# Attention scores of both heads from 64-row operands, engine order by query tile, and the MoE down product by token

**Profiler page.** How to read it: one execution, slowest core, us unless ns; L and a number is a source line. 1 busy time by engine, 2 the same in 40 slices (tenths; PEclk the granted TensorE clock), 3 DMA queues, 4 the chain that set the end, 5 groups by cost and what they waited for, 6 DMA issues and landing times.

```text
span 772.2 us, 15054 instructions
## 1 busy us (share of the span) xinstructions
PE 740.7 (96%) x5636; PEld 585.7 (76%) x5636; DVE 524.8 (68%) x1296; ACT 503.2 (65%) x966; POOL 72.0 (9%) x134
## 2 busy tenths in 40 slices
PE   7899999999999999999999999989999999999995
PEld 4677778877887887788788778868776776666663
DVE  5557666486666657666766765676559868877764
ACT  2576697678758777976877697669825554444432
POOL 1001000000100010001101000011001111010001
PEclk9999999999999999999999999999999999999998
DMA  5906004202500330150024006200053254444550
GB/s 152 261 22 145 1 2 115 50 2 49 130 2 2 81 85 5 30 137 28 3 55 110 2 12 141 96 15 14 1 111 76 51 139 97 98 102 106 124 126 27
DMA packets 29352, 54.09 MB, mean 70 GB/s; under 512 B 4192, under 2 KB 4832, under 8 KB 29280
## 3 DMA queue, kind: packets, MB, share of 16 engines
q1 hardware_dynamic: 29280, 53.13, 28.3%
HBM read 25.59 MB, written 2.36 MB: 36 GB/s over the span
## 4 chain that ended last, share of the span: by engine, by line
PE 84%; ACT 6%; DVE 4%; issue 3%; DMA 1%; POOL 1%; SPq 0%; DVEq 0%; POOLq 0%; ACTq 0%
PE sc L375 13%; PE sc L534 12%; PE ob L558 8%; PE mcb L458 8%; PE ob L387 7%; PE tb L398 7%; PE tb L387 7%; PE ob L398 6%; PE mcb L452 6%; PE mab L419 3%; ACT prob L616 3%; PE mcb L440 2%; PE mab L423 1%; ACT pt L608 1%; PE mcb L445 1%
## 5 line engine op out<-in xcount | busy, mean ns | idle before, releaser
L784 DVE TENSOR_REDUCE nmax<-sc 128x1 f32<-128x1024 f32 x128 | 155.7, 1218 | 124.9 <-PE sc L375 119.1
L616 ACT ACTIVATE prob<-sc,nmax 128x1024 f32<-128x1024 f32 x128 | 144.6, 1129 | 15.9 <-DVE nmax L784 15.9
L375 PE MATMUL sc<-kst,qst 128*128 128x512 f32 x496 | 146.3, 417 | 0.0
L608 ACT COPY pt<-ob 128x512 f32<-128x512 f32 x128 | 76.1, 594 | 63.3 <-PE ob L387 62.7
L534 PE MATMUL sc<-kst,qst 128*128 128x512 f32 x256 | 104.6, 490 | 0.0
L375 PEld LDWEIGHTS sc<-kst,qst 128*128 128x128 f32 x496 | 84.6, 191 | 11.0
L387 PE MATMUL ob<-ident,prob 128*128 128x128 f32 x512 | 79.8, 279 | 8.4 <-ACT att L622 4.6
L387 PE MATMUL tb<-ident,prob 128*128 128x128 f32 x512 | 80.0, 279 | 6.0 <-ACT prob L616 3.0
L608 ACT COPY pt<-tb 128x512 f32<-128x512 f32 x128 | 75.9, 593 | 14.7 <-PE tb L387 14.7
L534 PEld LDWEIGHTS sc<-kst,qst 128*128 128x128 f32 x256 | 48.0, 188 | 35.2 <-issue 29.5
L387 PEld LDWEIGHTS ob<-ident,prob 128*128 128x128 f32 x512 | 57.0, 141 | 21.6 <-ACT prob L616 8.0
(11 more groups left out here) (130 smaller groups left out, 1086.5 us busy)
## 6 DMA issues: line engine op xcount, KB each, us to landing
qst<-parts SPq DMA_DIRECT2D x56, 256.0 KB, 4.7
kst<-parts SPq DMA_DIRECT2D x64, 128.0 KB, 2.3
wb<-wrow SPq DMA_DIRECT2D x32, 256.0 KB, 4.8
prob<-wrow SPq DMA_DIRECT2D x32, 256.0 KB, 6.7
xn<-x_in SPq DMA_DIRECT2D x8, 256.0 KB, 6.6
out<-pt SPq DMA_DIRECT2D x8, 256.0 KB, 6.8
x<-x_in SPq DMA_DIRECT2D x3, 512.0 KB, 6.7
cw<-c_w SPq DMA_DIRECT2D x2, 515.0 KB, 5.0
```

The lines of the kernel that those rows point to most:

```text
L375: last = nc.tensor.matmul(sc[h][:, kh * HALF:(kh + 1) * HALF], qst[par][h][:, low, qt * P:(qt + 1) * P], kst[par][h][:, kh * HALF:(kh + 1) ...
L608: nc.scalar.copy(ptile(n, u // HEADS)[:, h, 4 * fill:4 * fill + 4, :], pvbank(k)[:].rearrange("p (k c) -> p k c", c=P)).then_inc(pv_draine ...
L616: nc.scalar.activation(prob[h][:], sc[h][:], ACT.Exp, bias=nmax[:, u % 4:u % 4 + 1], accum_out=rowsum[:, par, u:u + 1]).then_inc(exp_done, 1)
L784: nc.vector.tensor_reduce(nmax[:, u % 4:u % 4 + 1], sc[h][:], AX.X, ALU.max, negate=True).then_inc(max_done, 1)
```

**Starting point.**

| what | value |
| --- | --- |
| median time of 3 runs | 773.59 us (772.1 to 776.04) |
| the profiled execution, its time | 774.02 us |
| its span | 772.2 us, granted TensorE clock 0.993 of full |
| TensorE busy | 740.7 us, 96% of the span |
| VectorE / ScalarE busy | 524.8 us / 503.2 us |
| TensorE on the chain that ended last | 84% |
| TensorE busy from 0 to 45 us | 37.4 us |
| TensorE busy from 45 to 572 us (blocks 1 to 7 and the end of 0) | 513.3 us |
| TensorE busy from 572 to 765 us (MoE) | 190.0 us |
| row maximum on VectorE, mean of 128 | 1218 ns |
| exponential on ScalarE, mean of 128 | 1129 ns |
| copy of transposed probabilities, mean of 256 | 594 ns |
| score matmuls over 128 rows | 146.3 us for 496 |
| down product of the expert pairs (wide) | 65.9 us for 128 passes |
| second MLP product, 128 columns each | 60.5 us for 512 passes |
| transposes back of the MoE output | 4.8 us for 32 |

**Computes.**

```python
def layer(x):                                    # x: [4, 1024, 128]
    xl = ln(x, ln1_g, ln1_b)
    q, k, v = xl @ wq + bq, xl @ wk + bk, xl @ wv + bv      # 2 heads of 64
    q, k = rotary(q) / 8, rotary(k)
    probs = softmax(einsum('bqhd,bkhd->bhqk', q, k))
    x = x + einsum('bhqk,bkhd->bqhd', probs, v) @ wo
    h = ln(x, ln2_g, ln2_b) @ w1 + b1                       # 512 wide
    return x + (h * sigmoid(1.702 * h)) @ w2

x = layernorm(x + layer(layer(x)))
scores = sigmoid(x @ gate_w.T)                   # 16 experts
idx = top_k(scores + gate_b, 4)
comb = 2.5 * scores[idx] / sum(scores[idx])      # scattered to [tokens, 16]
for e in range(16):
    y += comb[:, e] * ((silu(x @ w1[e].T) * (x @ w3[e].T)) @ w2[e].T)
y += shared_expert(x)
out = layernorm(x + y)
```

**Patch.**

- The parts of q and k are kept as the projections leave them, both heads on 128 partitions, in two buffers for each parity of the block. There are no stacking DMAs. All 64 query tiles take their scores from 12 matmuls over 64 rows, alternating between the heads.
- TensorE computes the scores of both heads of the next query tile ahead of the transposes of the second unit of a tile, and the product with v moves from even to odd units. ScalarE copies both fills of a unit, then takes the exponential of the next tile's first head; that of its second head comes at the end of the odd unit. VectorE's maxima follow the same order. The fill numbers change with it.
- In the MoE part the down product takes the hidden values as the stationary operand and the weights as the moving one, so that its output has tokens on the partitions, in two alternating banks. The copy of its sum and the transposes back are gone, and the last tile's norm and store are done in two halves.
- The warm-up matmuls at the start of the kernel are placed and counted anew.

```diff
 def t_fill(n, u, half):
-    return BLOCK_FILLS * n + 2 * u + half + (u + 1) // 2 - (1 if (n, u) > (0, 0) else 0)
+    return BLOCK_FILLS * n + 5 * (u // 2) + 2 * (u % 2) + half - (1 if (n, u // 2) > (0, 0) else 0)
...
-    return BLOCK_FILLS * BLOCKS - 1 if n * TILES + t == PV_TILES - 1 else BLOCK_FILLS * n + 5 * (t + 1) + 1
+    return BLOCK_FILLS * BLOCKS - 1 if n * TILES + t == PV_TILES - 1 else BLOCK_FILLS * n + 5 * (t + 1) + 3
...
-        parts = [sb(f"parts{i}", [P, 2, HALF], F32R) for i in range(2)]
-        qst = [[sb(f"qst{p}{h}", [P, 2, SEQ], F32R) for h in range(HEADS)] for p in range(2)]
-        kst = [[sb(f"kst{p}{h}", [P, SEQ], F32R) for h in range(HEADS)] for p in range(2)]
+        xlow = [sb(f"xlow{i}", [P, HALF], F32R) for i in range(2)]
+        qk = [[sb(f"qk{p}{i}", [P, 2, SEQ], F32R) for i in range(2)] for p in range(2)]
+        w13x = [sb(f"w13x{i}", [P, SEQ], F32R) for i in range(2)]
...
+        def qk_part(par, i, low):
+            return qk[par][1 - i // 2][:, low, i % 2 * HALF:(i % 2 + 1) * HALF]
...
-            def stack(n, par, i):
-                sp.wait_ge(lo_done, QK * n + i + 1)
-                after(sp, scores_ready, UNITS * (n - 1))
-                for h in range(HEADS):
-                    for low in range(2):
...
-                        sp.dma_start(dst.bitcast(F32), src.bitcast(F32)).then_inc(stacked[i], 16)
...
-            def scores(n, par, u):
-                for low in range(2):
-                    for kh in range(2):
-                        last = nc.tensor.matmul(sc[h][:, kh * HALF:(kh + 1) * HALF], qst[par][h][:, low, qt * P:(qt + 1) * P],
-                                                kst[par][h][:, kh * HALF:(kh + 1) * HALF], start=low == 0, stop=low == 1)
-                last.then_inc(scores_ready, 1)
+            def scores(n, par, t):
+                if t == 0:
+                    pe.wait_ge(lo_done, QK * n + 3)
+                if t == TILES // 2:
+                    pe.wait_ge(lo_done, QK * (n + 1))
+                after(pe, exp_done, UNITS * n + HEADS * t)
                 for kh in range(2):
                     for ql, kl in ((0, 0), (1, 0), (0, 1)):
                         for h in range(HEADS):
                             rows = slice(h * DH, (h + 1) * DH)
-                            last = nc.tensor.matmul(sc[h][:, kh * HALF:(kh + 1) * HALF], xl2r[rows, ql, t * P:(t + 1) * P],
-                                                    parts[kh][rows, kl, :], start=(ql, kl) == (0, 0), stop=kl == 1)
+                            last = nc.tensor.matmul(sc[h][:, kh * HALF:(kh + 1) * HALF], qk[par][0][rows, ql, t * P:(t + 1) * P],
+                                                    qk[par][1][rows, kl, kh * HALF:(kh + 1) * HALF], start=(ql, kl) == (0, 0), stop=kl == 1)
...
             def iteration(n, par, has_a, has_c):          # TensorE
                 for u in range(UNITS):
+                    if u % 2 == 1 and u + 1 < UNITS:
+                        scores(n, par, u // 2 + 1)
+                    elif u % 2 == 1 and has_a:
+                        scores(n + 1, 1 - par, 0)
                     transpose_probs(n, u, 0)
                     transpose_probs(n, u, 1)
-                    if n == 0 and u + 2 < DIRECT:
-                        if u % 2 == 1:
-                            direct_scores(u // 2 + 1)
-                            warm_up(8)
-                    elif u + 2 < UNITS:
-                        scores(n, par, u + 2)
-                    elif has_a:
-                        scores(n + 1, 1 - par, u + 2 - UNITS)
+                    if n == 0 and u == 1:
+                        pe.wait_ge(proj_drained, A_FILLS)
+                        warm_up(6, mcb[:])
...
-                    if u >= 2 and u % 2 == 0:
+                    if u >= 3 and u % 2 == 1:
                         attend(n, par, u // 2 - 1)
-                    elif u == 0 and has_c:
+                    elif u == 1 and has_c:
                         attend(n - 1, 1 - par, TILES - 1)
...
             def down(e):
-                nc.tensor.matmul(ybank[:], w2e[:, p, :] if p < PAIRS else w2s[:], hx[s], start=p == 0,
-                                 stop=p == PAIRS).then_inc(down_done, 1)
-            def finish(g):
-                pe.wait_ge(yt_done, g + 1)
...
                 for t in range(HT):
-                    last = nc.tensor.transpose(mbank[:, t * P:(t + 1) * P], yt[:, t * P:(t + 1) * P], ident[:])
-                last.then_inc(f_filled, 1)
+                    last = nc.tensor.matmul(ybank[g % 2][:, t * P:(t + 1) * P], hx[s][:, t * P:(t + 1) * P],
+                                            w2e[:, p, :] if p < PAIRS else w2s[:], start=(p, t) == (0, 0), stop=(p, t) == (PAIRS, HT - 1),
+                                            skip_group_check=True)
+                last.then_inc(down_done, 1)
...
             def iteration(n, par, has_a, has_c):          # ScalarE
                 for u in range(UNITS):
+                    copy_probs(n, u, 0)
+                    if u == N2 and has_c:
+                        norm2_full(n - 1, 1)
+                    copy_probs(n, u, 1)
+                    if u % 2 == 1:
+                        exps_ahead(n, par, u + 1, has_a)
+                    if has_a and 0 <= u - A_QKV - 1 < QK:
+                        round_hi(n + 1, u - A_QKV - 1)
                     if u >= 3 and u % 2 == 1:
                         copy_attention(n, u // 2 - 1)
                     elif u == 1 and has_c:
                         copy_attention(n - 1, TILES - 1)
-                    copy_probs(n, u, 0)
-                    if u == N2 and has_c:
-                        norm2_full(n - 1, 1)
-                    if u + 1 < UNITS:
-                        exps(n, par, u + 1)
-                    elif has_a:
-                        exps(n + 1, 1 - par, u + 1 - UNITS)
-                    if has_a and 0 <= u - A_QKV - 1 < QK:
-                        round_hi(n + 1, u - A_QKV - 1)
-                    copy_probs(n, u, 1)
...
                         for kind, half, c, at in C_ORDER:
                             if at == u:
                                 mlp_item(n - 1, kind, half, c)
+                    if u % 2 == 1:
+                        exps_ahead(n, par, u + 2, has_a)
...
             def iteration(n, par, has_a, has_c):          # VectorE
                 for u in range(UNITS):
+                    if u % 2 == 1:
+                        maxes_ahead(n, u + 1, has_a)
...
-                    if u + 2 < UNITS:
-                        maxes(n, u + 2)
-                    elif has_a:
-                        maxes(n + 1, u + 2 - UNITS)
+                    if u % 2 == 1:
+                        maxes_ahead(n, u + 2, has_a)
...
-            for half in range(2):
-                v_out(0, 0, half)
             for u in range(2):
                 maxes(0, u)
+                v_out(0, 0, u)
...
-            for part in range(3):
-                finish(MTILES - 1, (MTILES - 1) % 2, part)
-            normalise_last()
+            for half in range(2):
+                finish_last(half)
+            for half in range(2):
+                normalise_last(half)
```

More of the change, by code:

```diff
@@ L68 @@
 ROUTES = 8
-DIRECT = 4
 PV_TILES = BLOCKS * TILES
@@ L153, in program @@
         hx = [spare[0][:, k * MT:(k + 1) * MT] for k in (4, 5, 6)]
-        yt = spare[1][:, 0:MT]
         z2, *res = (spare[1][:, k * MT:(k + 1) * MT].rearrange("p (t f) -> p t f", t=HT) for k in range(1, 4))
+        LAST_HALF = HT // 2
         zt = w13[0][:, 0:MT].rearrange("p (t f) -> p t f", t=HT)
[L158 to L161, removed]
+        whi, wlo = ([*(qk[0][i][:, k, j * 2 * P:(j + 1) * 2 * P] for i in range(2) for j in range(PAIRS // 2)),
+                     w13x[k][:, 0:2 * P]] for k in range(2))
+        xhi = [w13x[i][:, HALF:SEQ] for i in range(2)]
+        xlo = [xlow[i][:] for i in range(2)]
         sc = [ctx.enter_context(nc.psum_tensor(f"sc{h}", [P, SEQ], F32)) for h in range(HEADS)]
@@ L295, in store @@
                 sp.dma_start(out_v[g // 2, g % 2], res[g % 2][:]).then_inc(out_stored[g % 2], 16)
-            for i in range(QK):
-                stack(0, 0, i)
             for b in range(2, BATCH):
@@ L336, in _, with warm_up @@
                     store(g - 1)
-            store(MTILES - 1)
+            for half in range(2):
+                g, tiles = MTILES - 1, slice(half * LAST_HALF, (half + 1) * LAST_HALF)
+                sp.wait_ge(res_done, g + 1 + half)
+                sp.dma_start(out_v[g // 2, g % 2][:, tiles], res[g % 2][:, tiles]).then_inc(out_stored[g % 2], 16)
             for i in range(2):
-                sp.wait_ge(out_stored[i], 16 * MTILES // 2)
+                sp.wait_ge(out_stored[i], 16 * (MTILES // 2 + i))
         @block.tensor
         def _(pe):
-            def warm_up(count):
+            def warm_up(count, bank=None):
+                bank = sc[0][:, 0:HALF] if bank is None else bank
                 for _ in range(count):
```

(75 more changed lines are left out.)

63 lines of the change are left out of this document (11 added, 52 removed).

**Outcome.** New time over old: 1.0843, so slower.

The changed kernel takes 838.64 us (836.64 to 840.9), the kernel before 773.41 us in the same series: ratio 1.0843, 95% interval 1.0819 to 1.0867. It is 65 us slower; the forecast was 755 us.

What follows compares the result with a forecast made beforehand. TensorE was taken to bound the attention blocks; 21 (scores) + 1 (first block) + 0 (MoE products) + 2 (end) - 6 (new waits) = 18 us less, so 755 us, range 741 to 771.

Steps and rivals of the forecast that it cites:

- TensorE bounds the blocks: Seven blocks from 45 to 572 us: TensorE busy 513 of 527 us, the chain of waits nearly unbroken TensorE work.
- The gain of the 64-row scores: Scores of 62 changed query tiles: each 0.25 to 0.45 us cheaper, 15 to 28 us, say 21.
- What is given back: ScalarE's attention copy ahead of the second exponential: half to one us lost on some 12 more tiles, minus 6 us.
- Its slower case: In-order ScalarE chain becomes every tile's cycle: 0.7 us on 62 tiles, 43 lost against 24 gained, about 792; slower 0.08.
- The MoE part and the end: Down products lose 4 us at most against 4 us of dropped transposes; 2 us gained behind the last product.
- The first block: First block: no stacking DMAs and maxima ahead of the value copies give some 1 us.

Runs made afterwards that it cites:

- two kernels with the new order: Changed kernel with second exponential early and maxima behind the drain (836.38 us; eight matmuls 821.95), and with three places put right (810.02 us; eight matmuls 802.3).
- the kernel with the four moves: Changed kernel with both third-tile maxima ahead of the attention sum, other first-head maxima behind the projection's drain, MLP norm's full copy early: 789.14 us, ratio 1.0201.

**Why the prediction was wrong.**

**The main cause.** Forecast were 755 us, 18 us less than before; the kernel became 65 us slower, because the new order of work on VectorE and ScalarE puts long steps ahead of what TensorE needs next, and TensorE then stands still: its waits in the attention blocks rose from 12.7 to 67.0 us, and the clock that falls behind many of them cost 12.0 us in place of 1.7. That is 64 to 65 of the 67 us by which the attention part is longer; the rest is TensorE's own work, which was forecast to shrink by 21 us and grew by some 3. Four moves in those two queues, with TensorE's order and its 64-row scores as the change has them, gave 49.5 us back: 838.6 to 789.1 us.

The dearest place is the softmax of the third query tile. Both its row maxima were put behind an MLP norm of 1.1 us and the second half of the attention sum, 2.3 us. Moving only the first head's maximum ahead of them gave 5 us, since the next scores then waited 20.7 us for the second head's exponential; after two other places had been mended (28.6 us back in all), moving the second head's maximum too gave another 21 us. Put into the kernel before, the late maximum alone cost 31 us. The two other places, which gave 23 us together, are a maximum that waits for scores ahead of a projection's drain that was ready (11.3 us of waits), and a copy of the MLP norm behind an exponential and a copy of probabilities (9.9 us).

**What bounds the kernel.** The prediction said that TensorE bounds the blocks, busy 513 of 527 us. That was true, and it is why it misled: an engine at 97% shows that its feeders come in time, not by how much. In the old order the scores of each head were computed anew as soon as that head's exponential was done; the new one computes both heads' at once, after both exponentials, so every step between scores and the second exponential counts.

**The gain of the 64-row scores.** The prediction took 0.25 to 0.45 us a tile, 21 us in all, from the first block's 1.59 us against 1.86 us for two heads. This term was mis-sized too. Twelve matmuls were replaced by eight over all rows, head after head, in two kernels with the new order (the scores then have other values; only the cost counts). TensorE's own work became 0.17 and 0.24 us a tile longer once waits and clock are taken out. So within the new order the gain is 11 to 15 us. But the new order took most of it back: with eight matmuls in it TensorE's own work up to the first MoE product is some 551 us, against 539 in the kernel before, and with the twelve, in the kernel with the four moves, 537. Against the kernel before, 2 to 4 us were gained and not 21, an estimate from differences of busy and idle time. The length of the twelve by itself was right (the twelve take 1.66 us in the changed kernel, and the next group starts 1.59 us after their first); what was mis-sized is their surroundings. Before, scores started 0.79 to 0.85 us after the first transposes of a unit (one head of a query tile), and now the product behind them mostly starts after 0.93 us, twice a tile. Three MLP matmuls took 0.78 us to the next group where transposes followed, and take up to 1.09 us where scores follow. These account for it only in part as far as was measured. That two products over 64 rows run beside each other is also what the Trainium skill states in "TensorE: Matmul & The Clock Gate", "Part 3: Packing small matmuls — row/col tiling"; the trace agrees, with 12 in 1.66 us where one after another at 0.23 us they would need 2.8. And the form, as it is interleaved here, most likely has a price that was left out of the sum, since both heads' scores end together: with eight matmuls, head after head, the kernel was 14 and 8 us faster in spite of the longer work, with 17.7 and 12.1 us less of waits.

**What is given back.** Six us were set aside for new waits, the low end of 12 tiles at half to one us; they came to 54 us, and 10 us of clock. This is the step that failed worst. The prediction knew that the second exponential gates the next scores, but counted the queue of ScalarE alone and found that it nearly fits. It did not walk through VectorE's queue, where each maximum stands among norms, sums and drains that depend on the block's position. Its slower case, a ScalarE chain that costs 0.7 us on every one of 62 tiles, was wrong in mechanism as well: the first and the seventh query tile of a block lost nothing, the second lost 1.8 us and the sixth 3.0 us, and putting the second exponential ahead of the attention copy, which should have cured that chain, made the kernel 15 us slower (854.0 us), because transposes then waited for the bank that this copy frees.

**The clock.** It had no term. In the changed kernel the granted clock was 0.56 in the 2.6 us behind a wait of 2.35 us, and the next transposes started up to 0.86 us apart in place of 0.44. "TensorE: Matmul & The Clock Gate" in the Trainium skill, "What's actually happening", says that the array's clock is throttled by default and released by activity; the trace agrees: with TensorE at work again the granted clock was back at 1.00 from 334 to 340 us. In all 12.0 us were lost here, and none in the blocks of the kernel with the four moves, where no wait was longer than 1.5 us.

**The MoE part and the end.** Forecast: nothing for the products and 2 us gained behind the last one. Measured: 0.9 us lost and 2.6 us gained; alone on the kernel before, this part gave 1.6 us (772.1 against 773.7 us). This step held, though one figure in it slipped: 72 stages at 0.94 in place of 0.86 us make 6 us lost and not "4 at most", against 4.8 us of transposes back. **The first block** was to gain 1 us: its first transposes start 1.7 us sooner (21.2 against 22.9 us), and the block is then as long as before.

**Open.** The kernel with the four moves is still 15 us slower than the one before. Its trace shows 34.2 us of waits against 12.7, the largest being the first MLP products for ScalarE's drain (9.6 us). The fourth to the sixth and the eighth query tile of a block are still 0.7 to 1.4 us longer each than before. What mending these would give was not tried, so the 50 us that came back are shown to be order in the queues, and the rest is not.

**What to carry to other kernels.**

When a change alters the order of work around a bottleneck engine, walk each feeder's queue at each position of the block and ask what now stands between an input that is ready and the step that consumes it; the bottleneck's busy share says nothing of that slack. Filling two buffers in one interleaved group can save engine time but ties both to the slower consumer and delivers the first as late as the second. A wait that only moves when its cause is removed is not yet proof that the loop from scores through maximum and exponential to the next scores is too long: look what released the new wait, since here it was the same pair of steps ahead of the other head's maximum.

**What the hardware showed beyond that.**

Waits and clock do not go in step. Take the changed kernel with three moves (the third tile's first maximum ahead of the attention sum, the other first-head maxima behind the projection's drain, the copy of the MLP norm early) and scores from eight matmuls over 128 rows: there, six waits of 1.45 us and one of 3.36 us cost no clock at all (0.0 us lost). In its twin with 64-row scores the same places have six waits of 2.21 us and one of 4.11 us, and 12.0 us are lost. Some 0.8 us less in each of seven waits, 5 us in all, was thus worth twice as much in clock:

```profile
306.00:315.40 9.40, 6.98 (x81) 5.78 (x80) 7.48 (x26) 5.07 (x12) 1.26 (x2) 1.00 0.03 9
315.40:317.70 2.30, 2.27 (x13) 1.35 (x13) 0.00 (x0) 2.29 (x4) 0.00 (x0) 0.66 0.00 0
317.70:320.70 3.00, 3.00 (x17) 2.63 (x15) 2.91 (x7) 1.20 (x3) 0.00 (x0) 0.69 0.00 0
```

These are windows of the 64-row twin around one such wait (granted clock third from the end); the wait ends at 315.43 us. Nor is a fall certain: the first of the six waits of 2.21 us had no slower stretch behind it, nor had the one of 3.36 us. In the changed kernel the longest wait in the blocks, 3.24 us, ended at 565.8 us, and the granted clock was still 1.00 from 565 to 572 us; but it was 0.66 from 597 to 602 us, behind waits of at most 1.5 us. So what a wait costs in clock can't be told from its length alone.
